# Graph attention in two graph and feed-forward layers: VectorE's address computations moved behind weighings, and the weighings of a block's last quads moved past its last waits

## The chip, the cores and the metric

One core of one Trainium2 chip runs the whole program. The metric is the device time of one execution in microseconds (us). The kernel before takes 12955.27 us, the median of 3 runs (12946.88 to 12955.77).

## What is computed

Twelve thousand five hundred nodes with 256 numbers each go through four stages, each added to its input: a graph autoencoder, a mixture of experts, a graph attention and a feed-forward layer on the rows that a score selects. The change touches the graph attention alone:

```
ft = (feat @ W).reshape(n, H, D)                 # 8 heads of 32
a1 = jnp.einsum('nhd,hd->nh', ft, attn_l)
a2 = jnp.einsum('nhd,hd->nh', ft, attn_r)
e = jax.nn.leaky_relu(a1[src] + a2[dst], negative_slope=ALPHA)
m = jax.ops.segment_max(e, dst, num_segments=n)
ex = jnp.exp(e - m[dst])
s = jax.ops.segment_sum(ex, dst, num_segments=n)
alpha = ex / s[dst]
out = jax.ops.segment_sum(ft[src] * alpha[:, :, None], dst, num_segments=n)
```

The 212,500 edges are sorted by destination.

## The kernel before, in words

**Tiling.** The edges are cut into 1,760 steps (STEPS) of at most 128 edges, where all destinations of a step lie in one window of 128 nodes. A block is 16 steps, so there are 110 blocks (NB); four steps are a quad. Gathered source rows (8 heads of 32 numbers and a one, and a1) lie in `rows`, 48 slots, three blocks (PERIOD). The sums of all nodes lie in SBUF (`K.acc`, tile name `sums`).

**The engines in the attention.** GpSimd (POOL) gathers the rows of a step with one indirect DMA each (`section`, L1287 to L1294), eight to a section, as soon as ScalarE (ACT) has made that section's indices (`take`, L1306). ACT makes them in `refill(0)` and `refill(1)`, when TensorE (PE) has done the first 8 and all 16 matmuls of the block whose slots come free. TensorE multiplies a step's one-hot matrix (`sel`) by its weighted rows into one of four PSUM tiles (`sums`, L1449). VectorE (DVE) adds each result to its window (`add`, L1607), compares places to make the one-hot matrices, a quad at a time (`hots`, L1510), and multiplies the gathered rows by their softmax weights, a quad at a time (`weigh`, L1577).

**The maxima of a block** are found two blocks ahead in part: `local(m)` (two scans, m = b + 2), `along(m)`, `joined(m)` (L1539, reads the a2 values that TensorE's `own_attention(m)`, L1416, has spread over the edges), `crossing(m)` (L1546), and, one block ahead, `whole(n)` (two scans, L1551 and L1552, n = b + 1) and `exponents(n)`. TensorE turns the maxima of `whole(n)` (`maxima_turned`, L1434) before it goes on with the sums of steps 2 to 15 of block b. `rescale(b)` (L1599) comes before the first add of a block. `places(b, q)` loads a packed word and computes four window addresses for the adds of quad q on VectorE's sequencer (L568, L1587, L1589).

**What sets the order.** Every engine's program is written by hand; waits are semaphores, and each engine runs its instructions in order. VectorE's body for block b is `whole(n)`, `places` and `rescale(b)`, adds 0 and 1 of quad 0, `exponents(n)`, adds 2 and 3, weighing of quad 0 of block n, and so on, with the adds of the later quads between the weighings; at its end stand the weighing of quad 3, two `hots`, and then `joined(m)` and `crossing(m)`, which wait for TensorE's `own_attention(m)` and `carries_turned(m)` (L1428). TensorE's body ends with these two; the first two sums of the next block follow. A turn of the loop (`blocks`) covers three blocks.

## Time and profile before

| what | us |
|---|---|
| median of 3 runs | 12955.27 |
| the profiled execution, its own time | 12935.99 |
| its span on the core | 12934.3 |
| VectorE busy | 5018.1 |
| TensorE matmul busy | 6064.0 |
| GpSimd busy | 5028.5 |
| attention, first memset of its sums to its last add | 8078.1 to 11759.1 |

No engine is busy for half of the span; the attention is a ring of waits between four engines, and its time is read from the order of instructions in time rather than from busy shares. The granted TensorE clock is 0.5 or 1 of full speed in any stretch.

### The profile page before, as it was taken

To read this page: it belongs to the slowest core of one execution; us is meant where nothing else is said; L and a number is where in the kernel's file an instruction comes from. 1 tells how busy PE (TensorE), PEld (TensorE's weight loads), DVE (VectorE), ACT (ScalarE), POOL (GpSimd) and SP (SyncE) were. 2 spreads that over 40 slices of the span, in tenths; PEclk is the share of its full clock that TensorE was granted. 3 is DMA by queue.
4 is the path that set the end of the run, shared out by engine and by line. 5 is a ranking of instruction groups with operands and counts; after the bars stand their busy time and mean duration, and the time that the engine had idled before them with its cause. 6 is when DMAs were issued, how large, how long until landed. Compare 5 with 4: busy or idle time off the path is not lost. (4 is left out here: it accounts for less than half of the span.)

```text
span 12934.3 us, 124963 instructions
## 1 busy us (share of the span) xinstructions
PE 6064.0 (47%) x23840; PEld 4417.6 (34%) x23841; DVE 5018.1 (39%) x16052; ACT 1605.0 (12%) x3209; POOL 5028.5 (39%) x5307
## 2 busy tenths in 40 slices
PE   5633333333433333333479986344444444441599
PEld 3432222222322222222345554222232232221366
DVE  7623333333323323333321111555555555557311
ACT  0100000000000000000122212111111111111322
POOL 0046666566456666666300000444444444441000
PEclk5555555555555555555557776666666666665799
DMA  1111111111010000000000002223322322322000
GB/s 33 40 26 21 21 21 21 21 21 21 16 14 11 10 11 11 11 11 11 7 5 0 0 24 69 84 84 85 85 84 82 86 83 82 86 84 59 15 16 17
DMA packets 352968, 481.08 MB, mean 37 GB/s; under 512 B 147816, under 2 KB 253262, under 8 KB 352750
## 3 DMA queue, kind: packets, MB, share of 16 engines
q0 software_dynamic: 198016, 334.70, 11.2%
q1 hardware_dynamic: 154734, 144.44, 3.7%
q14 instruction: 200, 1.64, 0.0%
q8 instruction: 18, 0.29, 0.0%
HBM read 429.61 MB, written 49.16 MB: 37 GB/s over the span
## 5 line engine op out<-in xcount | busy, mean ns | idle before, releaser
L554 POOL DMA_INDIRECT conv_rows<-table,conv_idx x3520 | 3339.2, 949 | 2938.7 <-ACT conv_idx L544 1921.0
L628 PE MATMUL conv_pm<-conv_rows,conv_sel 128*128 128x64 f32 (+1 forms) x7040 | 1712.9, 416 | 3833.7 <-DVE conv_sel L600 2592.8
L1292 POOL DMA_INDIRECT att_rows<-ft_rows,att_idx x1760 | 1672.4, 950 | 3699.4 <-ACT att_idx L1306 3182.1
L628 PEld LDWEIGHTS conv_pm<-conv_rows,conv_sel 128*128 128x128 f32 x7040 | 1568.8, 328 | 3977.7 <-DVE conv_sel L600 2128.0
L616 DVE TENSOR_TENSOR acc<-acc,conv_pm 128x64 f32 (+1 forms) x3520 | 716.2, 203 | 2711.9 <-issue 2166.8
L600 DVE TENSOR_SCALAR conv_sel<-iota,edges,edge_w 128x128 f32<-128x128 f32 x3528 | 1049.1, 356 | 1129.8 <-issue 1094.8
L1449 PE MATMUL att_pm<-att_rows,att_sel 128*128 128x264 f32 x3520 | 1321.5, 530 | 231.9 <-DVE sums L1607 203.5
L1449 PEld LDWEIGHTS att_pm<-att_rows,att_sel 128*128 128x128 f32 x3520 | 841.2, 260 | 585.2 <-DVE sums L1607 345.4
L1607 DVE TENSOR_TENSOR sums<-sums,att_pm 128x264 f32 x1760 | 752.3, 427 | 198.6 <-issue 123.1
L544 ACT ACTIVATE conv_idx<-edges 128x8 int32 x440 | 91.5, 209 | 5415.7 <-PE conv_pm L628 2804.7
L1440 PE MATMUL att_pcf<-att_pe_row,att_sel 1*128 1x8 f32 x220 | 63.8, 361 | 1324.8 <-DVEq L1547 1215.8
L1577 DVE TENSOR_TENSOR att_rows<-att_rows,att_pwi 128x1056 f32<-128x1056 f32 x440 | 546.4, 1242 | 0.4 <-ACT att_pwi L1351 0.4
L1440 PEld LDWEIGHTS att_pcf<-att_pe_row,att_sel 1*128 1x128 f32 x220 | 54.3, 305 | 1387.3 <-DVEq L1547 840.4
L1539 DVE TENSOR_REDUCE att_a<-att_pma 128x128 f32<-128x384 f32 x110 | 61.2, 557 | 943.5 <-DMA conv_rows<-table,conv_idx 932.3
L1944 PE MATMUL ffn_py<-ffn_w2t,ffn_h 128*128 128x256 f32 x1600 | 372.1, 386 | 0.0
L1933 PE MATMUL ffn_ring<-ffn_xt,ffn_w1t 128*128 128x512 f32 x800 | 351.9, 596 | 8.3 <-ACT ffn_h L1918 6.9
L1350 ACT ACTIVATE att_pe_row<-att_df 1x8 f32<-1x8 f32 x110 | 22.9, 208 | 2406.9 <-DVE att_df L1568 2406.9
L1944 PEld LDWEIGHTS ffn_py<-ffn_w2t,ffn_h 128*128 128x128 f32 x1600 | 295.7, 190 | 69.4 <-issue 33.2
L362 PE MATMUL deg_pd<-deg_ew,deg_sel 128*128 x1760 | 250.5, 184 | 125.5 <-DVE deg_sel L332 92.0
L332 DVE TENSOR_SCALAR deg_sel<-iotab,edges 128x128 bf16<-128x128 bf16 x1760 | 296.0, 249 | 22.9 <-PE deg_pd L362 15.1
L1510 DVE TENSOR_TENSOR att_sel<-att_pwi,edges 128x512 f32<-128x512 f32 x440 | 290.9, 682 | 0.0
L362 PEld LDWEIGHTS deg_pd<-deg_ew,deg_sel 128*128 128x128 bf16 x1760 | 183.7, 104 | 192.6 <-issue 137.3
(304 smaller groups left out, 6754.3 us busy)
## 6 DMA issues: line engine op xcount, KB each, us to landing
conv_rows<-table,conv_idx POOLq DMA_INDIRECT x3520
att_bc<-places SPq DMA_DIRECT2D x110, 512.0 KB
att_rows<-ft_rows,att_idx POOLq DMA_INDIRECT x1760
ft_rows<-proj_ft SPq DMA_DIRECT2D x25, 544.0 KB
x_spilled<-x_rows SPq DMA_DIRECT2D x1, 12800.0 KB
elu_xg<-x_spilled SPq DMA_DIRECT2D x25, 512.0 KB
x_rows<-x SPq DMA_DIRECT2D x6, 2048.0 KB
out<-ffn_y SPq DMA_DIRECT2D x24, 512.0 KB
```

The source lines that it names most:

```text
L332: ins = dve.tensor_scalar(sel[:, k, :], K.iotab[:, :], K.edges[:, 1, ds(b * U + k, 1)], None, ALU.is_equal)
L362: ins = nc.tensor.matmul(pd[h][:, k * 3:k * 3 + 3], sel[:, k, :], ew3[:, ds(b * U + k, 1), :].rearrange("p a c -> p (a c)"), start=True, s ...
L554: pool.indirect_dma_start(out=dest(k), out_offset=None, in_=table, in_offset=bass.IndirectOffsetOnAxis(ap=idx[:, k:k + 1], axis=0)).then_i ...
L600: ins = dve.tensor_scalar(sel[:, q * QUAD + i, :], K.iota[:, :], K.edges[:, 1, ds(s, 1)], K.ew[:, ds(s, 1)], ALU.is_equal, ALU.mult)
L616: dve.tensor_tensor(a, a, pm[q % RING][:, i, :], ALU.add).then_inc(added, 1)
L628: ins = nc.tensor.matmul(pm[q % RING][:, i, :], sel[:, (q % RING) * QUAD + i, :], rows[:, k, :], start=True, stop=True)
L1292: pool.indirect_dma_start(out=rows[:, k, :], out_offset=None, in_=K.ftd, in_offset=bass.IndirectOffsetOnAxis(ap=idx[:, k:k + 1], axis=0)). ...
L1449: mm(pm[k][:, 0:WIDTH], sel[:, s, :], rows[:, slot(i, s), 0:WIDTH], start=True, stop=True).then_inc(mm_done, 1)
L1577: tt(r, r, p.unsqueeze(3).to_broadcast([P, QUAD, HEADS, H1]), ALU.mult).then_inc(weighed, 1)
L1607: tt(at[k], at[k], pm[k][:, 0:WIDTH], ALU.add).then_inc(added, 1)
L1933: ins = nc.tensor.matmul(ring[m % RING][:, :], w1t[:, k, m * P:(m + 1) * P], xt[h][:, k, :], start=(k == 0), stop=(k == 1))
L1944: ins = nc.tensor.matmul(py[:, i, :], h1[:, m, i * P:(i + 1) * P], w2t[:, m, :], start=False, stop=(m == M - 1))
```

## The change

In VectorE's program the weighing of quad 3 of a block is moved out of the body before it to the start of the block's own body, and the weighing of quad 2 and the one-hot matrices of quad 1 are moved behind `joined` and `crossing`. The one-hot matrices of quads 2 and 3 are made in the block's own body, between the first two adds and `exponents`. The other weighings stand one place later each. `places` of a quad now stands behind a weighing (for quad 0 behind that of quad 3, ahead of `whole(n)`). An odd add no longer waits for its own matmul: the even one before it waits for both. The loop's bookkeeping is written with a constant LONG = 3, so a turn is three blocks as now; the loop runs 35 turns in both, with five blocks behind it. The programs of the other engines keep their order.

```diff
-    PERIOD, PARTS = 3, 3
+    PERIOD, PARTS, LONG = 3, 3, 3
...
-    TURNS = NB // PERIOD
+    TURNS = (NB - 3) // LONG
...
             def add(b, q, where, k0=0, k1=QUAD):
                 at, order = where
                 for k in range(k0, k1):
                     dve.wait_ge(added, order[k])
-                    dve.wait_ge(mm_done, order[k] - (QUAD - 1))
+                    if k % 2 == 0:
+                        dve.wait_ge(mm_done, order[k] - (QUAD - 2))
                     tt(at[k], at[k], pm[k][:, 0:WIDTH], ALU.add).then_inc(added, 1)
...
                 own.turn(start, b, PER)
                 if not more:
                     own.base -= AHEAD
+                weigh(b, i, 3)
+                where = places(b, 0)
                 if more:
                     whole(n)
-                where = places(b, 0)
                 rescale(b, i, where)
                 add(b, 0, where, 0, 2)
+                hots(b, 2)
+                hots(b, 3)
                 if more:
                     exponents(n)
                 add(b, 0, where, 2, QUAD)
-                if more:
-                    weigh(n, ni, 0)
                 where = places(b, 1)
                 add(b, 1, where)
                 if more:
-                    weigh(n, ni, 1)
+                    weigh(n, i + 1, 0)
+                where = places(b, 2)
+                if more:
                     hots(n, 0)
-                where = places(b, 2)
                 add(b, 2, where)
                 if most:
                     local(m)
                 if more:
-                    weigh(n, ni, 2)
-                    hots(n, 1)
+                    weigh(n, i + 1, 1)
+                where = places(b, 3)
                 if most:
                     along(m)
-                where = places(b, 3)
                 add(b, 3, where)
-                if more:
-                    weigh(n, ni, 3)
-                    hots(n, 2)
-                    hots(n, 3)
                 if most:
                     joined(m)
                     crossing(m)
                     assert own.k == PER
+                if more:
+                    weigh(n, i + 1, 2)
+                    hots(n, 1)
```

VectorE, the end of one body and the start of the next, before. In these rows REGISTER_ALU and ISA are steps of the sequencer, L1607 are the adds, L1577 a weighing, L1510 a one-hot quad, L1539 `joined`, L1546 `crossing`, L1551 and L1552 `whole`:

```order
L1607 TENSOR_TENSOR sums<-sums,att_pm 128x264 x4
L1577 TENSOR_TENSOR att_rows<-att_rows,att_pwi 128x4x264
L1510 ISA
L1510 TENSOR_TENSOR att_sel<-att_pwi,edges 128x512
L1510 ISA
L1510 TENSOR_TENSOR att_sel<-att_pwi,edges 128x512
L1539 TENSOR_REDUCE att_a<-att_pma 128x128
L51 REGISTER_ALU
L1546 COPY att_cc<-att_pcf 128x2
L51 REGISTER_ALU
L1551 SCALAR_TENSOR_TENSOR att_my<-att_fl,att_cc,att_mx 128x128
```

The same place in the changed kernel (the adds are L1608 there):

```order
L1608 TENSOR_TENSOR sums<-sums,att_pm 128x264 x4
L1539 TENSOR_REDUCE att_a<-att_pma 128x128
L51 REGISTER_ALU
L1546 COPY att_cc<-att_pcf 128x2
L51 REGISTER_ALU
L1577 TENSOR_TENSOR att_rows<-att_rows,att_pwi 128x4x264
L1510 ISA
L1510 TENSOR_TENSOR att_sel<-att_pwi,edges 128x512
L1577 TENSOR_TENSOR att_rows<-att_rows,att_pwi 128x4x264
L568 ISA
L568 TENSOR_LOAD wpack
```

What stood ahead of `joined`, a weighing and two one-hot quads, is gone from there, and two weighings and a one-hot quad stand between `crossing` and `whole`.

VectorE from the first adds of a block to `exponents`, changed kernel (before, the row of L1560 followed the two adds, with no L1510 between):

```order
L1608 TENSOR_TENSOR sums<-sums,att_pm 128x264 x2
L1510 ISA
L1510 TENSOR_TENSOR att_sel<-att_pwi,edges 128x512
L1510 ISA
L1510 TENSOR_TENSOR att_sel<-att_pwi,edges 128x512
L1560 TENSOR_TENSOR att_uv<-att_rc,att_pma 1x8
```

The two one-hot quads of steps 8 to 15 stand here now, ahead of `exponents` and of the adds 2 and 3.

## Rows read from the trace of the kernel before

**Rows 1.** Waits from 9000 to 11000 us: waiting line, waited for, total us, times, longest
```profile
POOL att_rows L1292 <- ACT att_idx L1306: 802.9, 81, 16.4
DVE att_a L1539 <- DMA conv_rows<-table,conv_idx: 511.5, 55, 10.8
DVE att_my L1551 <- issue: 65.0, 26, 3.5
DVE sums L1599 <- issue: 51.2, 50, 1.0
```

**Rows 2.** Busy time of the engines from 9000 to 11000 us
```profile
9000.00:11000.00 2000.00, 884.71 (x3623) 584.06 (x3621) 1133.19 (x2465) 380.26 (x723) 914.07 (x963) 0.65 0.30 84
```

**Rows 3.** Timeline of one block: start us, us, engine, line, operation, idle before
```profile
9990.38 0.21 ACT L1306 ACTIVATE att_idx<-edges 128x8 int32 x1 [0.32 <-PE att_pm L1449]
...
9991.40 0.94 POOL L1292 DMA_INDIRECT att_rows<-ft_rows,att_idx  x1 [9.65 <-ACT att_idx L1306]
...
9997.29 0.55 PE L1416 MATMUL att_pma<-att_a2b,att_sel_t 128*128 x16
...
10002.63 1.28 DVE L1510 TENSOR_TENSOR att_sel<-att_pwi,edges 128x512 f32<-128x512 f32 x2
...
10010.19 0.95 POOL L1292 DMA_INDIRECT att_rows<-ft_rows,att_idx  x1 [0.30 <-issue]
10014.00 0.56 DVE L1539 TENSOR_REDUCE att_a<-att_pma 128x128 f32<-128x384 f32 x1 [10.09 <-DMA conv_rows<-table,conv_idx]
...
10015.02 0.48 DVE L1551 TENSOR_TENSOR_SCAN att_my<-att_fl,att_cc,att_mx 128x128 f32<-128x128 bf16 x1 [0.16 <-DVE att_cc L1546]
...
10016.08 0.47 PE L1434 MATMUL att_pma<-ident,att_mx 128*128 128x128 f32 x1 [0.52 <-DVE att_mx L1552]
...
10017.03 0.49 DVE L1599 SCALAR_TENSOR_TENSOR sums<-att_pcf,att_other,sums 128x264 f32 x1 [1.01 <-issue]
10017.65 0.98 DVE L1607 TENSOR_TENSOR sums<-sums,att_pm 128x264 f32 x2
...
10019.21 6.28 PE L1449 MATMUL att_pm<-att_rows,att_sel 128*128 128x264 f32 x16 [0.89 <-DVE sums L1607]
...
10019.97 0.88 DVE L1607 TENSOR_TENSOR sums<-sums,att_pm 128x264 f32 x2
...
10023.24 0.21 ACT L1306 ACTIVATE att_idx<-edges 128x8 int32 x1 [0.85 <-PE att_pm L1449]
```

**Rows 4.** Groups of VectorE's instructions, 8300 to 11700 us: count, busy, mean ns, idle before
```profile
L1577 DVE TENSOR_TENSOR att_rows<-att_rows,att_pwi 128x1056 f32<-128x1056 f32 x410 | 509.3, 1242 | 0.0
L1510 DVE TENSOR_TENSOR att_sel<-att_pwi,edges 128x512 f32<-128x512 f32 x411 | 271.9, 682 | 0.0
```

**Rows 5.** Timeline of the prologue: block 0 beside gathers, then block 1 without any
```profile
8128.03 0.58 PE L1416 MATMUL att_pma<-att_a2b,att_sel_t 128*128 x16 [23.68 <-issue]
...
8128.57 0.94 POOL L1292 DMA_INDIRECT att_rows<-ft_rows,att_idx  x1 [0.30 <-issue]
8136.45 0.56 DVE L1539 TENSOR_REDUCE att_a<-att_pma 128x128 f32<-128x384 f32 x1 [30.24 <-DMA conv_rows<-table,conv_idx]
...
8152.17 0.58 PE L1416 MATMUL att_pma<-att_a2b,att_sel_t 128*128 x16 [4.12 <-issue]
...
8152.79 0.56 DVE L1539 TENSOR_REDUCE att_a<-att_pma 128x128 f32<-128x384 f32 x1 [2.91 <-PE att_pma L1416]
```

**Rows 6.** Timeline at the end of a turn of the loop
```profile
10046.90 0.56 DVE L1539 TENSOR_REDUCE att_a<-att_pma 128x128 f32<-128x384 f32 x1 [10.74 <-DMA conv_rows<-table,conv_idx]
...
10050.92 0.48 DVE L1551 TENSOR_TENSOR_SCAN att_my<-att_fl,att_cc,att_mx 128x128 f32<-128x128 bf16 x1 [3.16 <-issue]
...
10058.89 0.21 ACT L1306 ACTIVATE att_idx<-edges 128x8 int32 x1 [0.36 <-PE att_pm L1449]
```

**Rows 7.** Timeline of every fifth block's other order of waits
```profile
9973.20 0.55 DVE L1539 TENSOR_REDUCE att_a<-att_pma 128x128 f32<-128x384 f32 x1
...
9984.62 0.49 DVE L1599 SCALAR_TENSOR_TENSOR sums<-att_pcf,att_other,sums 128x264 f32 x1 [5.17 <-DMA conv_rows<-table,conv_idx]
```

More of the change, by code:

```diff
@@ L1195, in attention @@
     WIDTH = HEADS * H1
-    TURNS = NB // PERIOD
-    assert PERIOD * SEGS == SLOTS and SEGS == 2 * SECT and (NB % PERIOD) * 2 < SECTS
+    TURNS = (NB - 3) // LONG
+    assert PERIOD * SEGS == SLOTS and SEGS == 2 * SECT and LONG % PERIOD == 0 and TURNS * LONG + 2 < NB
     with Phase(nc, "att") as ph:
@@ L1237, in blocks @@
         def blocks(eng, body):
-            with eng.Fori(0, TURNS - 1) as turn:
-                for i in range(PERIOD):
+            with eng.Fori(0, TURNS) as turn:
+                for i in range(LONG):
                     body(turn, i, True, True)
-            for b in range((TURNS - 1) * PERIOD, NB):
-                body(b // PERIOD, b % PERIOD, b < NB - 1, b < NB - 2)
-        block_of = lambda turn, i: turn * PERIOD + i
-        following = lambda turn, i, by: (turn + (i + by) // PERIOD, (i + by) % PERIOD)
-        slot = lambda i, s: i * SEGS + s
+            for b in range(TURNS * LONG, NB):
+                body(b // LONG, b % LONG, b < NB - 1, b < NB - 2)
+        block_of = lambda turn, i: turn * LONG + i
+        slot = lambda i, s: i % PERIOD * SEGS + s
         @block.sync
@@ L1309, in attention_of @@
             def attention_of(turn, i):
+                use, third = divmod(i, PERIOD)
                 for k in range(2):
-                    j = 2 * i + k
-                    act.wait_ge(gathered[j], turn * (SECT * 16) + SECT * 16)
+                    j = 2 * third + k
+                    act.wait_ge(gathered[j], turn * (LONG // PERIOD * SECT * 16) + (use + 1) * SECT * 16)
                     ins = act.activation(a1[:, k * SECT:(k + 1) * SECT, :],
@@ L1328, in columns @@
                 act.wait_ge(t_ready, n + 1)
-                act.activation(other[:, i:i + 1], sel_t[:, 0, 0:1], ACT.Copy, bias=1.0, scale=-1.0).then_inc(o_ready, 1)
+                act.activation(other[:, i % PERIOD:i % PERIOD + 1], sel_t[:, 0, 0:1], ACT.Copy, bias=1.0, scale=-1.0).then_inc(o_ready, 1)
             def ends(n):
@@ L1376, in refill @@
                     if not isinstance(turn, int) or 2 * b + k + SECTS < STEPS // SECT:
-                        take(b * 2 + (k + SECTS), 2 * i + k)
+                        take(b * 2 + (k + SECTS), (2 * i + k) % SECTS)
                 if more:
@@ L1385, in body @@
                 if most:
-                    columns(m, (i + 2) % PERIOD)
-                    attention_of(*following(turn, i, 2))
+                    columns(m, i + 2)
+                    attention_of(turn, i + 2)
                     ends(m)
@@ L1599, in rescale @@
                 own.then(dve.scalar_tensor_tensor(out=a, in0=pf.unsqueeze(2).to_broadcast([P, HEADS, H1]),
-                                                  scalar=other[:, i:i + 1], in1=a, op0=ALU.add, op1=ALU.mult))
+                                                  scalar=other[:, i % PERIOD:i % PERIOD + 1], in1=a, op0=ALU.add, op1=ALU.mult))
             def add(b, q, where, k0=0, k1=QUAD):
@@ L1611, in _ @@
             own.did(dve.memset(K.acc[:, :, :, :], 0.0))
-            for q in range(NQ):
-                hots(0, q)
+            hots(0, 0)
+            hots(0, 1)
             local(0)
@@ L1619, in _ @@
             exponents(0)
-            for q in range(NQ):
+            for q in range(NQ - 1):
                 weigh(0, 0, q)
@@ L1629, in body @@
                 b = block_of(turn, i)
-                n, m, ni = b + 1, b + 2, (i + 1) % PERIOD
+                n, m = b + 1, b + 2
                 own.turn(start, b, PER)
```

## The prediction

> **What bounds the kernel now.** I read the waits of the attention first, then one block in order of time, and then the places where a block differs from that one. From 9000 to 11000 us VectorE's largest wait is the one of `joined` (L1539), 511.5 us in 55 blocks, and GpSimd's is for ACT's indices, 802.9 us [rows 1]. GpSimd made 963 gathers in those 2000 us [rows 2], and 963 / 16 is 60.2 blocks, so a block takes 33.2 us, of which VectorE is busy 1133.19 / 60.2 = 18.8 us. Neither VectorE nor GpSimd is the bound by its busy time; a ring of waits is.
>
> The ring is seen in one block [rows 3]. ACT makes the indices at 9990.38, the 16 gathers start from 9991.40 to 10010.19, 1.25 us apart, and `joined` starts at 10014.00, 3.8 us after the last of them started. TensorE had issued the matmuls that it waits for (`own_attention`, L1416) at 9997.29, and VectorE had run out of work at 10002.63 + 1.28 = 10003.91. The profile names a DMA as what ended that wait. The prologue says what kind of wait this is [rows 5]: beside gathers `own_attention` at 8128.03 is followed by `joined` only at 8136.45, when the gathers are over, and for block 1, with no gather under way, the same pair stands at 8152.17 and 8152.79, 0.6 us apart. So I take it as a rule of this kernel that TensorE's signals from `own_attention` on reach VectorE only when the run of 16 gathers is over; why, the rows do not tell.
>
> That gives two pieces. **Piece A**, from the indices to `joined`, is 10014.00 - 9990.38 = 23.6 us: 16 gathers and their end. VectorE idles through 10.1 us of it, and nothing that VectorE does less in it makes it shorter. **Piece B**, from `joined` to the next indices, is 10023.24 - 10014.00 = 9.2 us: `joined`, `crossing`, `whole` (10015.02), TensorE's turn of the maxima (10016.08), its sums of steps 4 to 7 (from 10019.21), and ACT (10023.24). A and B are 32.9 us. Two exceptions: at the end of a turn `whole` starts 3.16 us late after the jump [rows 6], and piece B there is 10058.89 - 10046.90 = 12.0 us; and in every fifth block `joined` is let go early (9973.20) but `rescale` (L1599) is then held, until 9984.62 [rows 7], and B, counted from there, is 9990.38 - 9984.62 = 5.8 us. The check: 5 x 23.6 + 4 x 9.2 + 5.8 + 5/3 x 2.8 = 165.3 us for five blocks, against 5 x 33.2 = 166.
>
> **The change, part by part.**
>
> *The weighing of quad 3 and the one-hot quads 2 and 3 leave the place ahead of `joined`.* They lie inside piece A, where VectorE then waits 10.1 us [rows 3]. Taking away 1.24 + 2 x 0.68 = 2.6 us there [rows 4] gives nothing: the wait becomes longer by as much. The same holds for the weighings that stand one place later, since they stay in piece A or on VectorE beside TensorE's sums.
>
> *The weighing of quad 2, the one-hot quad 1 and the weighing of quad 3 go between `crossing` and `whole`.* This is piece B. Consecutive instructions of VectorE overlap a little in the trace: the two one-hot quads together take 1.28 us [rows 3], 0.60 for each further one, and I take 1.16 for a weighing that another instruction follows, against its mean of 1.24 [rows 4]. So `whole` starts 1.16 + 0.60 + 1.16 = 2.9 us later. TensorE's turn of the maxima waits for it and the sums of steps 2 to 7 stand behind that turn, the next indices behind step 7. All of 2.9 us is on the path: +2.9 us in an ordinary block.
>
> *The addresses of quad 0 are computed beside the weighing.* Before, `rescale` starts with an idle time of 1.01 us ahead of it [rows 3], 51.2 us in 50 blocks [rows 1]. Now they are done before `whole` ends, and the first add starts 1.0 us earlier against `whole`. But TensorE begins its step 4 at 10019.21, 1.1 us after the first add ended (10017.65 + 0.43), behind its own address computations for quads 0 and 1, which stand behind the turn of the maxima (10016.08) and take the 3.1 us between. So the 1.0 us on VectorE is not on the path there. I take 0; the other end is a gain of 1.0 a block. The addresses of quads 1 to 3 lie in stretches where VectorE waits anyway in piece A: 0.
>
> *The one-hot quads 2 and 3 between add 1 and `exponents`.* `exponents` and the adds 2 and 3 start 1.28 us later than before against the adds 0 and 1, but these start 1.0 earlier, and TensorE's steps 6 and 7, which need the adds 2 and 3, come 0.9 and 1.8 us after step 5 at its granted 0.5. From `joined`, add 3 ends at about 10.2 and step 7 can start at about 11. It is hidden by about 0.8 us: 0 in an ordinary block. If that cover is gone, it costs up to 1.28. In a fifth block, where the first adds are let go together with TensorE's sums, nothing covers it: +1.2 us there, in place of the 2.9, since both weighings run while `rescale` is held.
>
> *The jump of the loop.* The sequencer reaches it while the weighing of quad 2 and the one-hot quad are under way (1.8 us), where it reached it with nothing left to do. Of the 3.0 us some 1.5 remain, but the addresses behind the weighing of quad 3 then come 0.3 late. I take -1.1 us in each turn that ends in an ordinary block, 4 in 5: -0.3 us a block. Its bounds are 0 (nothing overlaps) and -0.6.
>
> *Merged waits of the adds.* One wait less for each odd add, and an even one waits for two matmuls. VectorE's adds run 0.45 us apart beside finished matmuls in piece A; in piece B the add of step 4 waits for step 5, and none of it is on the path to step 7. 0.
>
> **Sum.** (4 x 2.9 + 1.2) / 5 = 2.6, less 0.3, is 2.3 us a block. Times 105 blocks of the loop it is +240 us; the last five, some of them without gathers, add nothing that I count. The profiled execution has its own time of 12935.99 us and would be 13176; the median of the three runs lies 19 us above that execution, so the median becomes **13195 us**, 1.9% slower. Something below 0.2% (26 us) a measurement of this kernel cannot tell from no change. The least of the terms together (2.9 to 1.9 in ordinary blocks with the gain of rescale, -0.6 for the jump) is (4 x 1.9 + 1.2) / 5 - 0.6 = 1.2 us a block, +120 us: 13080. The most (4.2 in ordinary blocks, 1.2 in fifths, 0 for the jump) is 3.6 us a block, +380 us: 13335.
>
> **The rivals.**
>
> *All moved work on the path* (a price above mine). The sums of steps 6 and 7 wait for the adds behind the one-hot quads, and the TensorE clock, granted 0.65 on average [rows 2], falls to half in more of a block since its pause is longer. Then 2.9 + 1.3 us and up to 0.9 for one more slow sum: 4.2 to 5.1 in every block, +440 to +535 us, 13395 to 13490. For it speaks that the cover is only 0.8 us. Chance 0.1.
>
> *The hold is a matter of VectorE's load* (the other side). If TensorE's signals came through as in the fifth block, with `joined` let go some 6 us after `own_attention` [rows 7] in all blocks because VectorE has less work ahead of it, the ring would fall back on GpSimd's 16 x 1.25 + 1.0 = 21.0 us and VectorE's 18.8 us with its waits, some 24 us a block: -9 x 105 = -945 us, 12010. It decides from the point where `joined` starts before about 10005 in the block shown. Against it: the 55 waits of 60 end at the gathers, however early VectorE ran out of work, and in block 0 VectorE was idle for 30.24 us [rows 5]. Chance 0.04.
>
> *TensorE absorbs the weighings* (also the other side). If the turn of the maxima did not stand between `whole` and step 4 for the ring, only the savings remain: 1.0 us of rescale and 1.5 / 3 of the jump, -1.5 us a block, -160 us, 12795. It needs 2.9 us of slack between `whole` and the sums. Against it: TensorE starts L1434 0.06 us after `whole` ends and does its next sums directly behind [rows 3]. Chance 0.05.
>
> *The port* (no change). In the trace the gathers start 1.25 us apart both beside weighings (9991.40 on) and beside an idle VectorE (up to 10010.19): no weighing slows a gather. If each weighing did, two weighings less in piece A would shorten it by 2 x 1.24 = 2.5 us, the moved work would cost 2.3, and the time would stay within 26 us of now. The Trainium skill ("SBUF — State Buffer", "SBUF: two separate sides") has such a rule: VectorE and GpSimd share a port pair under an exclusive lock, and a VectorE operation in a two-port mode keeps GpSimd from writing descriptors; by that rule the sum would be about 0 if a weighing took the lock. The even 1.25 us do not bear that out for this kernel's operations. Chance 0.04.
>
> **How the numbers follow.** My forecast has 0.77, the rivals 0.10, 0.04, 0.05 and 0.04. Slower by over 0.2% is 0.77 + 0.10, less 0.02 for terms that I have not seen: 0.85. Faster is 0.04 + 0.05 and 0.01 of those: 0.1. The same is 0.04 and the other 0.01: 0.05. The range leaves out the fast rivals and the upper half of the dear one: 13060 to 13400 us; it holds my bounds of 13080 and 13335, and the low half of the first rival.
>
> **What would show it.** Right: `joined` still starts 3.8 us after the start of a run's last gather, with its idle time grown from 10.1 to about 13 us; `whole` starts about 4 us after `joined` instead of 1.0; the next indices come about 12.1 us after `joined` instead of 9.2; the idle time ahead of `rescale` is gone; the stall after the jump is about 1.5 us, now ahead of a weighing; the gathers of 2000 us fall from 963 to about 900. Wrong: `joined` let go before the gathers end in most blocks (then far faster), or TensorE's step 4 not later against `joined` (then the weighings were hidden).

## The result, and the profile after

| | us |
|---|---|
| before, median of 6 runs | 12947.42 (12929.31 to 12955.77) |
| after, median of 6 runs | 13125.01 (13101.42 to 13150.07) |
| ratio after to before, with its 95% interval | 1.0137 (1.0123 to 1.0151) |
| the profiled execution after, its own time | 13167.15 |
| its span | 13165.4 |

The changed kernel is 1.4% slower: 178 us between the medians, where the prediction said 240, and 13195 us was 70 us too high.

The waits of the kernel after from 9000 to 11000 us (waiting line, what ended the wait, total us, times, longest), the rows that answer to [rows 1]:

```profile
POOL att_rows L1291 <- ACT att_idx L1305: 870.2, 65, 18.0
...
DVE att_a L1539 <- DMA conv_rows<-table,conv_idx: 616.7, 55, 14.3
...
DVE sums L1608 <- PE att_pm L1449: 79.1, 88, 1.4
DVE att_cc L1546 <- DMA conv_rows<-table,conv_idx: 71.1, 35, 3.7
...
DVE att_rows L1577 <- issue: 26.4, 20, 1.7
```

The busy time of the same stretch, as in [rows 2]:

```profile
9000.00:11000.00 2000.00, 822.14 (x3431) 549.72 (x3430) 1076.42 (x2344) 363.67 (x689) 868.02 (x913) 0.65 0.28 80
```

Every engine is less busy, because fewer blocks fit: GpSimd made 913 gathers where it made 963. VectorE's wait at `joined` grew by 105 us. The row of `whole` behind `issue` (65.0 us in 26 waits before, the stall after the jump) is gone; 26.4 us in 20 waits stand ahead of a weighing instead. New is a row of `crossing` that waits 35 times for what `joined` had waited for.

One block of the kernel after in order of time (start us, us, engine, line, operation, idle before), against [rows 3]:

```profile
10004.93 0.95 POOL L1291 DMA_INDIRECT att_rows<-ft_rows,att_idx  x1 [0.30 <-issue]
10007.93 0.56 DVE L1539 TENSOR_REDUCE att_a<-att_pma 128x128 f32<-128x384 f32 x1 [13.56 <-DMA conv_rows<-table,conv_idx]
...
10009.00 1.25 DVE L1577 TENSOR_TENSOR att_rows<-att_rows,att_pwi 128x1056 f32<-128x1056 f32 x1 [0.15 <-DVE att_cc L1546]
10010.17 0.68 DVE L1510 TENSOR_TENSOR att_sel<-att_pwi,edges 128x512 f32<-128x512 f32 x1
10010.77 1.24 DVE L1577 TENSOR_TENSOR att_rows<-att_rows,att_pwi 128x1056 f32<-128x1056 f32 x1
10011.93 0.48 DVE L1551 TENSOR_TENSOR_SCAN att_my<-att_fl,att_cc,att_mx 128x128 f32<-128x128 bf16 x1
...
10012.84 0.47 DVE L1599 SCALAR_TENSOR_TENSOR sums<-att_pcf,att_other,sums 128x264 f32 x1
...
10016.09 5.98 PE L1449 MATMUL att_pm<-att_rows,att_sel 128*128 128x264 f32 x16 [0.88 <-DVE att_sel L1510]
...
10020.13 0.21 ACT L1305 ACTIVATE att_idx<-edges 128x8 int32 x1 [0.85 <-PE att_pm L1449]
```

`joined` starts 3.0 us after the run's last gather started (3.8 before) with 13.56 us of idle time ahead of it. From 10009.00 to 10011.93 are the 2.93 us of the two weighings and the one-hot quad; `whole` starts 4.0 us after `joined` and the next indices 12.2 us after it, where it was 1.0 and 9.2. The idle 1.01 us ahead of `rescale` is gone, and TensorE's 16 passes from 10016.09 have no gap in them, so the one-hot quads between the adds hide.

The next block of the same kernel is another kind, which the kernel before showed only in every fifth block:

```profile
10024.90 1.11 POOL L1291 DMA_INDIRECT att_rows<-ft_rows,att_idx  x1 [0.30 <-issue]
...
10038.82 0.95 POOL L1291 DMA_INDIRECT att_rows<-ft_rows,att_idx  x1 [0.30 <-issue]
10039.59 0.56 DVE L1539 TENSOR_REDUCE att_a<-att_pma 128x128 f32<-128x384 f32 x1 [10.09 <-DMA conv_rows<-table,conv_idx]
10040.07 0.95 POOL L1291 DMA_INDIRECT att_rows<-ft_rows,att_idx  x1 [0.30 <-issue]
10042.43 0.16 DVE L1546 COPY att_cc<-att_pcf 128x2 f32<-128x2 f32 x1 [2.28 <-DMA conv_rows<-table,conv_idx]
```

`joined` starts between two gathers, 19.5 us after its indices (10020.13) and not 23.6, and `crossing` is held in its place until 2.4 us after the last gather's start.

Over the 102 blocks of the loop from its third on, read by the starts of ACT's indices, of `joined`, `crossing` and `rescale` (one profiled execution of each kernel). Blocks with a turn's end stand by themselves, since they hold the stall after the jump; "early" is a block, not a fifth one, whose `joined` starts over 1 us ahead of `crossing`, and its difference is taken to the blocks before of the same place in the turn:

| kind of block | before: blocks, mean us | after: blocks, mean us | difference |
|---|---|---|---|
| within a turn, `crossing` right behind `joined` | 54, 32.84 | 23, 35.57 | +2.73 |
| within a turn, early | 0 | 31, 34.89 | +2.05 |
| at a turn's end, `crossing` right behind `joined` | 28, 35.77 | 24, 37.39 | +1.62 |
| at a turn's end, early | 0 | 4, 36.81 | +1.04 |
| fifth blocks (a gap of 2.45 us behind the first gather) | 20, 31.11 | 20, 31.76 | +0.65 |
| all | 102, 33.30 | 102, 35.09 | +1.79 |

1.79 x 102 = 183 us accounts for the 178 between the medians.

### The profile page after: what moved, and what is told of

It is laid out like the page before. It is cut to its first block and busy times, and to the rows that moved or that the text cites. A ratio compares the mean times of both kernels' runs of the same rounds, so it can differ in the third digit from the quotient of the medians.

```text
span 13165.4 us, 123943 instructions
## 1 busy us (share of the span) xinstructions
PE 6047.1 (46%) x23840; PEld 4414.6 (34%) x23841; DVE 5016.2 (38%) x16052; ACT 1605.1 (12%) x3209; POOL 5023.5 (38%) x5307
## 5 line engine op out<-in xcount | busy, mean ns | idle before, releaser
L1449 PE MATMUL att_pm<-att_rows,att_sel 128*128 128x264 f32 x3520 | 1287.4, 519 | 166.4 <-DVE sums L1608 81.2
L1608 DVE TENSOR_TENSOR sums<-sums,att_pm 128x264 f32 x1760 | 752.4, 428 | 204.8 <-PE att_pm L1449 147.3
L1577 DVE TENSOR_TENSOR att_rows<-att_rows,att_pwi 128x1056 f32<-128x1056 f32 x440 | 547.2, 1244 | 63.5 <-issue 46.4
L1539 DVE TENSOR_REDUCE att_a<-att_pma 128x128 f32<-128x384 f32 x110 | 61.3, 557 | 1238.3 <-DMA conv_rows<-table,conv_idx 1201.8
L1510 DVE TENSOR_TENSOR att_sel<-att_pwi,edges 128x512 f32<-128x512 f32 x440 | 290.9, 682 | 0.0
L1434 PE MATMUL att_pma<-ident,att_mx 128*128 128x128 f32 x110 | 52.2, 475 | 435.0 <-DVE att_mx L1552 394.1
```

The source lines that it names most:

```text
L1449: mm(pm[k][:, 0:WIDTH], sel[:, s, :], rows[:, slot(i, s), 0:WIDTH], start=True, stop=True).then_inc(mm_done, 1)
L1510: tt(sel[:, at:at + QUAD, :], count.unsqueeze(1).to_broadcast([P, QUAD, P]), K.edges[:, 1, ds(s, QUAD)].unsqueeze(2).to_broadcast([P, QUAD ...
L1577: tt(r, r, p.unsqueeze(3).to_broadcast([P, QUAD, HEADS, H1]), ALU.mult).then_inc(weighed, 1)
L1608: tt(at[k], at[k], pm[k][:, 0:WIDTH], ALU.add).then_inc(added, 1)
```

## The experiments

Each ratio is against the kernel before on the same chip. The last three columns are taken over the same 102 blocks as above, from one profiled execution. The chips differ (the kernel before takes 12943 us on one and 13129 on another), so a small difference between two rows is to be read from the ratios and not from the cycles. Where `joined` is let go early and `crossing` held, the column from `joined` to the indices holds that wait too. "The hold" in the text below is the time from TensorE's 16 matmuls of `own_attention` to `joined`.

| run | us | before on that chip | ratio (95%) | indices to `joined`, median | `joined` to indices, median | cycle, mean |
|---|---|---|---|---|---|---|
| before | | | | 23.64 | 9.26 | 33.30 |
| after | 13125.01 | 12947.42 | 1.0137 (1.0123 to 1.0151) | 22.23 | 13.81 | 35.09 |
| half the gathers | 11873.79 | 12943.06 | one run | 13.1 | 9.23 | 23.29 |
| fixed addresses | 12873.81 | 12943.06 | one run | 23.61 | 8.69 | 32.91 |
| no `own_attention` | 12798.22 | 13129.1 | one run | 13.44 | 17.32 | 30.80 |
| one wide matmul | 12775.6 | 13129.1 | one run | 13.44 | 17.33 | 30.71 |
| merged waits alone | 12914.29 | 12943.06 | 0.9985 (0.9975 to 0.9995) | 23.61 | 9.97 | 33.11 |
| one-hot quads alone | 13210.23 | 13129.1 | 1.0063 (1.0049 to 1.0077) | 23.78 | 9.92 | 34.07 |
| after, quad 2 put back | 13265.43 | 13129.1 | 1.0107 (1.0091 to 1.0122) | 23.79 | 10.66 | 34.99 |
| TensorE's addresses early | 12931.44 | 12943.06 | 0.9993 (0.9984 to 1.0002) | 23.68 | 8.59 | 33.21 |
| before, pause after 8 | 12863.2 | 12953.3 | 0.9937 (0.9921 to 0.9954) | 25.19 | 9.24 | 32.23 |
| after, pause after 8 | 12278.01 | 12953.3 | 0.9484 (0.9468 to 0.9500) | 13.39 | 12.19 | 26.61 |
| before, pause after 12 | 12613.69 | 13153.36 | 0.9590 (0.9574 to 0.9606) | 18.25 | 9.26 | 28.88 |
| before, pause after 10 | 12427.02 | 13153.36 | 0.9459 (0.9441 to 0.9477) | 16.45 | 9.25 | 27.11 |

The first question was whether piece A belongs to the gathers at all; the second, what each moved part costs alone; the third, whether the hold can be broken.

What is held can be read for the block of [rows 3] from the times at which the trace has TensorE's semaphores change. The signal of `own_attention`, whose matmuls ran at 9997.29, changes at 10013.98; that of `carries_turned` (9998.90) at 10014.03; those of the next block's first two sums (10000.22) at 10014.08 and 10014.12. Signals from earlier in the same run of gathers are not held: one of the sums changes at 9997.02, and ACT's second indices follow TensorE at 9997.60, 6.2 us after the first gather.

### Half of the gathers

```diff
-                for k in range(j * SECT, (j + 1) * SECT):
+                for k in range(j * SECT, (j + 1) * SECT, 2):
...
-                    act.wait_ge(gathered[j], turn * (SECT * 16) + SECT * 16)
+                    act.wait_ge(gathered[j], turn * (SECT * 8) + SECT * 8)
```

> The kernel before with every second gather of the attention left out (its slots keep old rows, so the attention's output is not the reference's). If the signals of TensorE from own_attention on are held until the run of gathers is over (my reading), the run of 8 gathers ends 8 x 1.25 = 10 us earlier, joined (L1539) starts about 13.6 us after the indices instead of 23.6 (VectorE itself is ready by 13.5), a block falls from 33.3 to about 23.5 us and the whole to about 11900 us. Rival: the hold is a fixed 16.4 us after own_attention, whatever the gathers do; then joined stays 23.6 us after the indices and the time stays near 12940.

Half of the gathered rows are left out; GpSimd fills the tile with ones ahead of the loop instead. Indices, `own_attention`, a run's last gather and `joined` of one block, whose indices were made at 9497.33:

```profile
9502.09 1.07 POOL L1293 DMA_INDIRECT att_rows<-ft_rows,att_idx  x1 [0.30 <-issue]
...
9503.98 0.55 PE L1419 MATMUL att_pma<-att_a2b,att_sel_t 128*128 x16
...
9505.31 0.94 POOL L1293 DMA_INDIRECT att_rows<-ft_rows,att_idx  x1 [2.16 <-ACT att_idx L1309]
...
9509.06 0.95 POOL L1293 DMA_INDIRECT att_rows<-ft_rows,att_idx  x1 [0.30 <-issue]
9510.52 0.55 DVE L1542 TENSOR_REDUCE att_a<-att_pma 128x128 f32<-128x384 f32 x1
9519.37 0.21 ACT L1309 ACTIVATE att_idx<-edges 128x8 int32 x1 [0.38 <-PE att_pm L1452]
```

`joined` has no idle time ahead of it: the signal was there before VectorE had done its other work, 6.5 us after the matmuls. In the kernel before the same pair is 16.7 us apart [rows 3]. VectorE's work ahead of `joined` and the 16 matmuls are unchanged, so the hold of piece A follows the gathers. Two things changed at once here, though: there are fewer gathers, and they stand in two runs of 4 with 2.16 us of idle time between them.

### Is it the matmuls of `own_attention`?

```diff
-                    ins = mm(pa[:, s * PARTS * HEADS:(s + 1) * PARTS * HEADS], sel_t[:, s, :], at[s], start=True,
+                    ins = mm(pa[:, s * PARTS * HEADS:(s + 1) * PARTS * HEADS], sel_t[:, s, :],
+                             a2b[:, s, :, :].rearrange("p c h -> p (c h)"), start=True,
                              stop=True)
```

> The kernel before with own_attention's matmuls reading a2 at fixed addresses (windows 0 to 15) instead of those in registers, so the attention's weights are not the reference's; the register work stays. If register addresses are what makes TensorE's signals wait for the gathers, joined starts within 2 us of own_attention and the time falls to about 12000 us. If it is something else about these matmuls or their place, joined still waits for the end of the gathers and the time stays near 12940.

These matmuls read fixed windows, not those that the plan names. The median from the indices to `joined` stayed at 23.6 us and the hold at 15.9; `joined` to the indices, where the addresses were in the way, fell to 8.69. That the operands' addresses come from registers is not the cause.

```diff
                 gate(pe, passed)
-                for s in range(SEGS):
-                    ins = mm(pa[:, s * PARTS * HEADS:(s + 1) * PARTS * HEADS], sel_t[:, s, :], at[s], start=True,
-                             stop=True)
-                ins.then_inc(a_done, 1)
+                pe.sem_inc(a_done, 1)
```

> The kernel before without own_attention's 16 matmuls; TensorE gives their signal by itself (the a2 values are zeros, so the weights are not the reference's). If these matmuls are what starts the hold of TensorE's signals, joined and crossing start within 2 us of TensorE's signals though gathers are under way, and a block falls to about 24 us: near 12000 us. If the hold comes from the gathers alone, whatever TensorE did before, crossing or rescale is held until the gathers end and the time stays near 12900.

```diff
-                ins.then_inc(a_done, 1)
+                mm(pa[:, 0:SEGS * PARTS * HEADS], sel_t[:, 0, :],
+                   a2b[:, 0:SEGS, :, :].rearrange("p w c h -> p (w c h)"), start=True, stop=True).then_inc(a_done, 1)
```

> The kernel before with one matmul of 384 columns in place of own_attention's 16 of 24 (weights not the reference's). If the number of short matmuls behind each other starts the hold, it is gone: near 12000 us. If any bf16 matmul there does, or the gathers alone, joined still waits for the end of the gathers: near 12900.

The first of these leaves the 16 matmuls out and its sequencer gives the signal; the second puts one matmul of 384 columns in their place, on the first step's matrix alone. Both start `joined` 13.4 us after the indices, when VectorE gets to it. Yet the cycle falls by 2.5 us only. The timeline of the kernel without `own_attention` says where the rest went:

```profile
9984.78 0.21 ACT L1306 ACTIVATE att_idx<-edges 128x8 int32 x1 [0.34 <-PE att_pm L1446]
...
9998.21 0.54 DVE L1537 TENSOR_REDUCE att_a<-att_pma 128x128 f32<-128x384 f32 x1
...
10004.85 0.95 POOL L1292 DMA_INDIRECT att_rows<-ft_rows,att_idx  x1 [0.30 <-issue]
10009.86 0.49 DVE L1597 SCALAR_TENSOR_TENSOR sums<-att_pcf,att_other,sums 128x264 f32 x1 [8.57 <-DMA conv_rows<-table,conv_idx]
```

`joined` is free, and now `rescale`, which needs a later signal of TensorE, idles 8.57 us until 5.0 us after the last gather's start. So the hold is no property of `own_attention`; with `joined` free, the wait shifts to the next step of the ring.

The trace has two reasons for it. TensorE's matmul for `rescale` ran at 9999.18, and its signal changes at 10009.27. But VectorE's sequencer, which computes the addresses of `rescale` in that time, is slow as well, and its last address step ends only at 10009.7. Its ALU steps on those addresses early in the same run of gathers (9985 to 9995 us) and late in it (10004 to 10009 us), in ns (least, median, most):

```profile
L1585 DVEq ALU_OP  x8: 40/40/45, 9986.0 to 9993.7; - x8
...
L1585 DVEq ALU_OP  x1: 698/698/698, 10007.8 to 10007.8; - x1
```

This is no single row. Over the attention of this kernel 538 of 2314 ALU and register steps of VectorE's and TensorE's sequencers that begin from 8 us after a run's first gather until 5 us after its last take 0.6 to 1.0 us; none of the 3153 in the first 8 us of a run does, and none of the 2698 that begin later than 5 us after its last gather.

### The parts of the change, one at a time

```diff
-                    dve.wait_ge(mm_done, order[k] - (QUAD - 1))
+                    if k % 2 == 0:
+                        dve.wait_ge(mm_done, order[k] - (QUAD - 2))
```

> The kernel before with the merged waits of the adds alone (an even add waits for two matmuls, an odd one for none). My reading: none of it is on the path, 0 +- 20 us. Rival: the even add of step 4 or 6 that now waits for a second matmul at half clock puts up to 0.9 us on the path of each block, +95 us (ratio 1.007).

A ratio of 0.9985, 0.0015 x 12943 = 19 us to the good: its interval leaves 1 out, but it is below the 0.2% that the prediction calls no change. In 12 of its 82 blocks other than fifths `joined` is let go early, which happens in none of the kernel before.

```diff
                 add(b, 0, where, 0, 2)
+                hots(b, 2)
+                hots(b, 3)
...
                     weigh(n, ni, 3)
-                    hots(n, 2)
-                    hots(n, 3)
```

> The kernel before with one part of the change: the one-hot quads 2 and 3 are made between adds 0 and 1 and exponents of the block's own body. Without the 1.0 us that the change saves ahead of rescale, exponents and adds 2 and 3 are 1.28 us later; step 6 then waits for add 2 and step 7 for add 3, which I work out as +0.6 us in an ordinary block and +1.2 in a fifth: +0.7 us, +75 us (ratio 1.006). Rival: TensorE's half clock covers it all, ratio 1.000.

In before's order this alone costs 1.0063, near the 1.006 expected, and the piece from `joined` to the indices grows by 0.66 us in the median. There `rescale` still starts about 1.0 us late, so the cover that the prediction counted (adds that start 1.0 earlier) is missing; in the kernel after, which has it, TensorE shows no gap. That the earlier addresses are what hides the one-hot quads there is argued from this, since no run has the earlier addresses alone. The sum came out for another reason than expected, too: of the 0.77 x 102 = 79 us in the cycles, 53 stand in the fifth blocks, which lost their short form (33.77 us and not 31.11, where +1.2 was expected).

```diff
+                if more:
+                    weigh(n, i + 1, 2)
+                    hots(n, 1)
                 if most:
                     joined(m)
                     crossing(m)
-                if more:
-                    weigh(n, i + 1, 2)
-                    hots(n, 1)
```

> The changed kernel with one part undone: the weighing of quad 2 and the one-hot quad 1 stand ahead of joined again, the weighing of quad 3 stays at the start of the block's own body. By my sum only the 1.16 us of the weighing of quad 3 is then left between crossing and whole: whole starts 2.2 us after joined, an ordinary block costs +1.2 us against the kernel before, and the jump is covered by nothing; 0.8 x 1.2 to 1.2 us a block, +95 to +125 us (ratio 1.007 to 1.010; the whole change had 1.0137). If the cost of the change were in the one-hot quads 2 and 3 or in the merged waits, which stay, the ratio would stay near 1.0137.

This is the kernel after with 1.8 us of VectorE's work put back ahead of `joined`. The piece from `joined` to the indices falls from 12.2 to 10.66, as it should, and `whole` starts 2.43 us after `joined`. But the ratio falls only from 1.0137 to 1.0107, some 0.4 us a block of the 1.5, and stays just above the 1.007 to 1.010 expected. The early releases went with it: in none of its 82 blocks other than fifths is `joined` let go more than 1 us ahead of `crossing` (35 in the kernel after), and its fifth blocks take 33.67 us, not 31.76. A slower gather like that of 10024.90 (1.08 us or more) stands in 68 of these 82 blocks, so such a gather alone does not let a signal through.

### The ring's other half: TensorE's addresses

```diff
                 sums(b, i, 0, 0, 2)
+                if most:
+                    at += own_places(m, 0) + own_places(m, 1)
                 if more:
                     pe.wait_ge(c_kept, b + 2)
...
                 sums(b, i, 0, 2, QUAD)
-                if most:
-                    at += own_places(m, 0) + own_places(m, 1)
```

> The kernel before with one edit on TensorE: its address computations for quads 0 and 1 of own_attention stand behind the first two sums, in the time in which it waits for crossing, instead of behind the sums of steps 2 and 3. My reading: step 4 starts when its add is done, 1.1 us earlier, and step 7 is bound by add 3 instead: piece B falls from 9.2 to about 8.1 us, -1.1 us a block, -110 us (ratio 0.991). Rival: VectorE's adds and the clock set step 7 anyway, and the time stays.

A miss. It was meant for the kernel before, whose TensorE computes addresses for 3.1 us between the turn of the maxima and step 4. `joined` to the indices fell by 0.67 us only, and the ratio is 0.9993. ACT's rows show what is late next:

```profile
9957.40 1.99 ACT L1321 ACTIVATE att_sel_t<-att_bc,ncol 128x2048 bf16<-128x2048 bf16 x1
...
9959.29 0.19 ACT L1306 ACTIVATE att_idx<-edges 128x8 int32 x1
```

The indices follow `distances` (L1321) with no idle time; before, they waited 0.85 us for TensorE [rows 3]. And the fifth blocks lost their short form: the mean from the indices to `crossing` rose from 23.18 to 24.41 us.

### A pause in the gathers

The hold goes with an unbroken run. So GpSimd is made to wait, between a block's first 8 gathers and its last 8, for the `joined` that would otherwise be held:

```diff
                 pool.wait_ge(idx_ready, turn * SECTS + j + 1)
+                if j % 2:
+                    pool.wait_ge(a2_kept, turn * (SECTS // 2) + j // 2 + 1)
```

> Before, with GpSimd made to wait ahead of every block's second section of 8 gathers until the joined sums of the block two ahead of the weighings are in place. Theory (TensorE's signals are held by an unbroken run of gathers): the pause lets them through as in the run with half of the gathers; joined starts some 13 to 14.5 us after the indices, the second section's 8 gathers (10 us) run from there, the crossing starts 1 to 2 us after joined, and the cycle falls from 33.3 us to 24 to 28: 12050 to 12500 us. Rival (only the wait for the sums is freed, and the later signals, of the crossing, of the factor and of the sums of blocks, are held by the second section, which now follows on the next block's first): joined at 14 but rescale at 25 or later, cycle 30 to 31, as in the runs without the 16 matmuls: 12700 to 12850 us. Second rival (the hold is not of the gathers): joined stays at 23 us, and the second section comes only behind it, cycle near 40, 13700 us.

> The same pause in the kernel after. By the theory VectorE is now what the address ring waits for: with the hold gone, the weighing and the one-hot that before does ahead of joined lie in the cycle either way, so after should come within 1 per cent of the paused kernel before (12050 to 12500 us), and could be below it if the addresses behind the weighings let joined start as soon as the signal comes. If the later signals are held instead: 12850 to 13000 us, with the 1.4 per cent between the two orders kept.

Before's order gained 0.6% and the changed order 5.2%. I had expected both at about the same time; the changed order lies in the range given, and before's order came out beside the rival's 12700 to 12850 us. In before's order the cycles come in threes, of 22 to 27, 34.4 and 37.5 us (30 of 102 up to 26 us, 69 over 30). This is one of the long ones:

```profile
9656.57 0.94 POOL L1294 DMA_INDIRECT att_rows<-ft_rows,att_idx  x1 [6.69 <-DVEq L1543]
...
9664.40 0.21 ACT L1308 ACTIVATE att_idx<-edges 128x8 int32 x1 [0.74 <-issue]
...
9674.99 0.43 DVE L1609 TENSOR_TENSOR sums<-sums,att_pm 128x264 f32 x1 [8.20 <-issue]
9675.33 0.95 POOL L1294 DMA_INDIRECT att_rows<-ft_rows,att_idx  x1 [0.30 <-issue]
...
9677.77 0.18 PEld L1402 LDWEIGHTS att_pxr<-ident,att_a 128*128 128x128 f32 x1 [11.66 <-issue]
```

The second section starts at 9656.57 and needs 8 x 1.25 = 10 us. The next indices are there at 9664.40, 9.2 us after `joined`, so the next block's first section follows with no gap: 16 gathers up to 9675.33 are one run again, and the adds (8.20 us) are late at another place of the ring. It is not a held signal that the trace shows ahead of them, but VectorE's sequencer on their addresses (9664 to 9676 us), in ns, and below it the same steps of the kernel before (9990 to 10000 us):

```profile
L1589 DVEq ALU_OP  x4: 697/701/707, 9665.8 to 9672.8; - x4
...
L1587 DVEq ALU_OP  x8: 40/40/45, 9991.6 to 9999.4; - x8
```

The changed order with the same pause does not come to this:

```profile
9411.20 0.55 DVE L1541 TENSOR_REDUCE att_a<-att_pma 128x128 f32<-128x384 f32 x1
...
9412.62 0.94 POOL L1293 DMA_INDIRECT att_rows<-ft_rows,att_idx  x1 [6.65 <-DVEq L1543]
...
9421.39 0.95 POOL L1293 DMA_INDIRECT att_rows<-ft_rows,att_idx  x1 [0.30 <-issue]
...
9423.32 0.21 ACT L1307 ACTIVATE att_idx<-edges 128x8 int32 x1 [0.83 <-issue]
...
9424.34 0.94 POOL L1293 DMA_INDIRECT att_rows<-ft_rows,att_idx  x1 [2.01 <-ACT att_idx L1307]
```

Its indices come 12.1 us after `joined`, later than the second section ends, and GpSimd idles 2.01 us: a second gap. What makes the change slower by itself, the longer piece B, is what keeps the runs apart here. Of the rows of VectorE's sequencer in the attention 759 of 9075 last 0.6 to 0.8 us in before's order with the pause, and 35 of 8065 here. From 9000 to 11000 us:

```profile
9000.00:11000.00 2000.00, 1186.86 (x4476) 778.96 (x4476) 1412.71 (x3070) 469.59 (x898) 1140.75 (x1200) 0.66 0.37 105
```

1200 gathers are 75 blocks, 26.7 us each. If that is the reason, before's order needs no longer piece B, only a shorter piece of gathers behind the pause. Two kernels in before's order have the pause behind 12 and behind 10 gathers:

```diff
                 for k in range(j * SECT, (j + 1) * SECT):
+                    if k % (2 * SECT) == SECT + 4:
+                        pool.wait_ge(a2_kept, turn * (SECTS // 2) + j // 2 + 1)
+                        pool.sem_inc(paused, 1)
```

> Before's order with the pause moved: GpSimd waits for the joined sums behind the block's first 12 gathers instead of its first 8. Theory (it was not the pause that failed in before's order but the gap behind it: with the pause after 8, the last 8 gathers take 10 us from joined while the next indices come 9.2 us after joined, so they run on into the next block's gathers as one unbroken run of 16, and there the signals are held): with 4 gathers behind the pause the run ends some 5 to 6 us after joined, a gap of 3 us or more stands ahead of the next block's first gather, joined starts at 15 to 16.5 us after the indices (at the end of the 12 gathers, 1.0 + 12 x 1.25 us), the indices 9.2 us later, and the cycle is 24.5 to 26 us in nearly all blocks, not in one of three: 12050 to 12300 us. Rival (two of three blocks are slow for another reason, before's order itself): cycles of 34 and 37 us remain, 12750 to 13000 us.

The one with 10 has `SECT + 2` in that line:

> The same with the pause behind the first 10 gathers. Theory: joined at 13.5 to 14.5 us, the last 6 gathers end 8.4 us after joined, the next block's first gather starts 10.2 us after joined, so a gap of 1.8 us, about that of the paused kernel after (2.0): cycle 23 to 25 us if such a gap is enough, 12000 to 12250 us; if it is not, a part of the blocks falls back to 34 us and the time lies between 12250 and 12850 us.

The groups of cycles of 34.4 and 37.5 us are gone (with 12 none of the 102 passes 31.1 us; with 10 seven pass 32, none 34.1), and the ratios are 0.9590 and 0.9459. The mechanism holds; my sizes were too kind. With 12 the time is 12614 us, outside the 12050 to 12300 expected and short of the rival's 12750, on a chip where the kernel before takes 13153; with 10 it is 12427, where 12000 to 12250 was expected if the gap is enough. `joined` comes not at the end of the 12 gathers but 3.5 us after the last one's start, at 18.25 us in the median and not 15 to 16.5:

```profile
9847.84 0.94 POOL L1296 DMA_INDIRECT att_rows<-ft_rows,att_idx  x1 [0.30 <-issue]
9851.32 0.56 DVE L1543 TENSOR_REDUCE att_a<-att_pma 128x128 f32<-128x384 f32 x1 [5.26 <-DMA conv_rows<-table,conv_idx]
...
9852.74 0.95 POOL L1296 DMA_INDIRECT att_rows<-ft_rows,att_idx  x1 [3.96 <-DVEq L1545]
```

That is the 3.8 us of [rows 3] once more: a run lets go about 3 to 4 us after its last gather started (median 3.4 with 12 gathers ahead of the pause, 2.9 with 10). With 10 gathers the median from the indices is 16.45, later than my 13.5 to 14.5 for the same reason. The two best versions, at 0.9459 and 0.9484, have intervals that just overlap; both beat the kernels before and after by over 5%.

## Why the prediction was right, point by point

*What bounds the kernel.* Right, and now shown: the ring of waits whose longer piece is the run of gathers. Halving the gathers took the hold away, and breaking the run did so with all gathers in place. The prediction spoke of signals "from `own_attention` on"; the runs without its matmuls show that a later signal of TensorE is held in its place. The rule was too narrow on one side: late in a run the sequencers of VectorE and TensorE are slow themselves, 0.70 us for a step of 0.04, which the prediction did not have. In the kernels before and after VectorE mostly waits at `joined` through that time, so the sum hardly depends on it.

*The moved work ahead of `joined` gives nothing.* Right in the block shown (idle 13.56 us, said about 13).

*The weighings and the one-hot quad ahead of `whole`: +2.9.* Right: 2.93 us in the block shown, and the next indices 12.2 us after `joined` (said 12.1). Over all blocks within a turn that are no fifth ones, the piece from `crossing` to the next indices grew from 8.49 to 11.40 us where `crossing` is right behind `joined`, and to 11.35 in early blocks: 2.9 us in both.

*The addresses of quad 0: 0, the one-hot quads: 0 with a cover of 0.8.* Right together, as the 2.9 us leave nothing for either. Taken apart, the one-hot quads without the earlier `rescale` cost 0.66 us in the median piece from `joined` to the indices.

*The jump: -1.1 a turn, -0.3 a block.* Right: among blocks with `crossing` right behind `joined`, those at a turn's end took 2.93 us more than the others before and 1.82 after, 1.11 us less a turn.

*The merged waits: 0.* Right within what was called no change: 0.15% to the good, alone.

*The fifth block: +1.2.* Too much: +0.65. The piece from `rescale` to the indices grew by 1.0 us (5.8 to 6.8 in the mean), and `rescale` came 0.4 us earlier. The 14 fifth blocks within a turn grew by 1.0; the 6 at a turn's end, for which the sum took nothing off for the jump, fell by 0.2. That is 11 us of the sum.

*Piece A stays as it is.* This is the term that was mis-sized: it was put at no change, and from the indices to `crossing` it fell. By its terms the prediction has 54 x 2.9 + 28 x 1.8 + 20 x 1.2 = 231 us for these 102 blocks, and 182 were measured. Of the 49 between them 34 are of piece A: in the 31 early blocks within a turn `crossing` starts 23.53 us after the indices and not 24.35, in the 4 at a turn's end 23.66 and not 24.37, and in the other 47 it starts 0.05 to 0.18 us sooner. The fifth blocks are 11 of the 49, and the rest 4. The other 13 of the 62 us by which +240 was too high are the three blocks outside the 102, rounding, and the 5 us between 183 and 178.

The early releases do not come from the order alone: the merged waits in before's order have 12 of them and the kernel with quad 2 put back, which has the merged waits too, has none. They come in steps of 0.70 us, `joined` being 1.4, 2.1, 2.8, 3.5, 4.2 or 4.9 us ahead of `crossing`, the same 0.70 us as the slow steps of the sequencers. What lets a signal through is not settled: 34 of the 35 have a gather of 1.08 us or more in their run, but 23 of the other 47 have one too, and 68 blocks with one in the other kernel are held.

*Was there luck in it?* A little. The two terms that were too high, piece A and the fifth blocks, err the same way, and the time is still 70 us from the forecast. The prediction also said that its range up to 13400 holds the low half of the first rival, which ran from 13395 to 13490; it holds 5 us of those 95.

*The rivals.* None came. The one in which VectorE's load makes the hold is refuted by the one-hot quads alone, which unload VectorE ahead of `joined` and leave it held (23.78 us in the median). A fall that it spoke of, to some 24 us a block, came only with GpSimd's pause, and to 26.6. The port rival asked for gathers slowed by weighings. In the kernel after nearly all stand 1.25 us apart as before, beside weighings and beside an idle VectorE; one that takes 1.11 us has its follower 1.41 us behind it, which costs a run 0.16 us and not 2.5.

## What to carry to other kernels

When a wait ends with the end of another engine's run of DMA issues and not with its producer, taking work away from the waiting engine ahead of it gives nothing: look for a place to break that run. Where a row says that an engine waited for nothing ("issue"), look at the steps of its sequencer too. Work that is moved out of such an idle stretch should land in no shorter piece of the ring, where every microsecond of it counts; and once the stretch is gone, the order that was worse can be the better one (the changed order is 1.4% slower alone, 5.2% faster than the old kernel with the pause, where the old order with the same pause gains 0.6%). Edits of one change are to be measured together as well as apart.

## What the runs showed of the hardware

- TensorE's signals are late while GpSimd issues an unbroken run of indirect DMAs, in the block of [rows 3] those from some 6 us after the first gather on: 16.7 us from the matmuls to `joined` in a run of 16 gathers, 6.5 us or less where 8 gathers stand in two runs of 4 with 2.16 us between them, 0.6 us with no gather at all [rows 5]. What in the chip holds them no row tells.
- In the same time the sequencers of VectorE and TensorE take 0.70 us for steps of 0.04 to 0.10: in the kernel without `own_attention`'s matmuls none of 3153 steps in the first 8 us of a run, 538 of 2314 from there to 5 us after its last gather, none of 2698 later. Whether the held signals and the slow steps have one cause was not tested.
- A run lets go 3.0 to 3.9 us after its last gather's start in the kernels before and after where `crossing` is right behind `joined` (median 3.8), and 3.4 us with the pause behind 12 gathers.
- Which step of the ring is held depends on the order: with one matmul, or none, in place of the 16, `joined` was free and `rescale` was held until 5.0 us after the last gather in the block shown.
- The stall after the loop's jump is 3.16 us of idle time where the sequencer meets it with nothing under way [rows 6], 3.1 us in the paused kernels of the old order too, and at most 1.7 us where a weighing and a one-hot quad run beside it. The Trainium skill ("Runtime: NRT & Kernel Launch", "Instruction fetch mechanics") says that a taken branch to a page that is not at hand waits for a fetch of it. No run here changed the size of the loop's body, so that this is the stall was not shown.
